# A recommendation model's forward pass: which tiles have their last embedding column fetched by SyncE

**Profile.** How to read it: one execution, slowest core, us unless ns; L and a number is a source line. 1 busy time by engine, 2 the same in 40 slices (tenths; PEclk the granted TensorE clock), 3 DMA queues, 4 the chain that set the end, 5 groups by cost and what they waited for, 6 DMA issues and landing times.

```text
span 531.6 us, 8152 instructions
## 1 busy us (share of the span) xinstructions
PE 446.1 (84%) x2262; PEld 235.5 (44%) x2262; DVE 155.5 (29%) x299; ACT 149.0 (28%) x334; POOL 386.0 (73%) x411
## 2 busy tenths in 40 slices
PE   6958968696896979879786997979689699998997
PEld 1225334352443535334343443535245254536686
DVE  2212403332141331403332141433214232342333
ACT  2404214230231422214240241323124131513422
POOL 5777777777777777777777777777777777777740
PEclk9998979799797998979899898989979799999999
DMA  8321121111111111111111111111111111111100
GB/s 265 114 44 27 29 78 27 28 30 25 28 28 27 30 27 28 28 26 29 28 27 28 28 28 28 29 26 30 26 28 30 25 30 28 28 28 29 25 22 3
DMA packets 19203, 19.55 MB, mean 37 GB/s; under 512 B 9520, under 2 KB 10547, under 8 KB 19145
## 3 DMA queue, kind: packets, MB, share of 16 engines
q0 software_dynamic: 13024, 13.36, 11.5%
q1 hardware_dynamic: 5714, 5.33, 3.2%
q10 hardware_dynamic: 420, 0.34, 0.2%
HBM read 18.99 MB, written 0.01 MB: 36 GB/s over the span
## 4 chain that ended last, share of the span: by engine, by line
POOL 56%; issue 21%; PE 17%; DMA 3%; ACT 1%; DVE 1%; POOLq 0%
POOL emb L301 55%; PE l_ps L747 6%; DMA emb<-table_dram,rows 3%; PE l_ps L755 3%; PE gram_ps L726 3%; POOL own L301 1%; PE tr_ps L688 1%; PE l_ps L738 1%; PE tr_ps L779 1%; PE l_ps L762 1%; ACT h L537 1%; DVE pairs L361 1%; PE tr_ps L709 0%; DMA first_sb<-first_dram 0%; PE tr_ps L784 0%
## 5 line engine op out<-in xcount | busy, mean ns | idle before, releaser
L301 POOL DMA_INDIRECT emb<-table_dram,rows x398 | 377.3, 948 | 124.3 <-issue 119.2
L747 PE MATMUL l_ps<-w_sb,feat 128*128 128x512 f32 x390 | 205.3, 677 | 1.3 <-DVE feat L347 0.9
L747 PEld LDWEIGHTS l_ps<-w_sb,feat 128*128 128x128 f32 x390 | 81.1, 218 | 105.1 <-issue 100.6
L688 PE MATMUL tr_ps<-ident_sb,emb 128*128 128x128 f32 x195 | 36.2, 309 | 56.0 <-DMA emb<-table_dram,rows 55.0
L380 DVE COPY gram_c<-gram_ps 32x432 f32<-32x432 f32 x60 | 36.6, 609 | 146.0 <-PE gram_ps L726 143.0
L688 PEld LDWEIGHTS tr_ps<-ident_sb,emb 128*128 128x128 f32 x195 | 25.3, 155 | 86.9 <-issue 77.6
L726 PEld LDWEIGHTS gram_ps<-slots 64*128 64x128 f32 x960 | 55.9, 188 | 15.3 <-issue 13.4
L726 PE MATMUL gram_ps<-slots 64*128 64x108 f32 x960 | 61.2, 277 | 1.1 <-DVE gram_c L380 1.0
L520 ACT COPY gram_c<-gram_ps 32x432 f32<-32x432 f32 x60 | 30.5, 509 | 109.7 <-PE gram_ps L726 109.0
L347 DVE COPY feat<-tr_ps 128x512 f32<-128x512 f32 (+2 forms) x33 | 16.1, 489 | 154.4 <-PE tr_ps L688 151.2
L500 ACT COPY feat<-tr_ps 128x512 f32<-128x512 f32 (+1 forms) x32 | 18.5, 577 | 129.1 <-PE tr_ps L688 128.2
(11 more groups left out here) (112 smaller groups left out, 211.4 us busy)
## 6 DMA issues: line engine op xcount, KB each, us to landing
own<-table_dram SPq DMA_DIRECT2D x1152, 0.2 KB
emb<-table_dram,rows POOLq DMA_INDIRECT x398, 2.4
w_sb<-ow_dram SPq DMA_DIRECT2D x3, 1024.0 KB, 9.6
w1p_sb<-ow_pairs_dram SPq DMA_DIRECT2D x1, 708.0 KB
w_sb<-ow_dram SPq DMA_DIRECT2D x1, 512.0 KB, 3.8
w_sb<-ow_dram SPq DMA_DIRECT2D x1, 256.0 KB, 12.2
idx_raw<-idx_dram ACTq DMA_DIRECT2D x1, 208.0 KB, 6.5
own<-table_dram,rows POOLq DMA_INDIRECT x9, 2.4
```

The lines of the kernel that those rows point to most:

```text
L301: pool.indirect_dma_start(out=pair_of(t, c // 2)[:, c % 2 * D:(c % 2 + 1) * D], out_offset=None, in_=table, in_offset=bass.IndirectOffsetO ...
L688: last = nc.tensor.transpose(tr_ps[:, n % 2, (k - a) * P:(k - a + 1) * P], pair_of(t, k), ident_sb[:])
L747: nc.tensor.matmul(l1_ps[t % 2][:], feat[t % 2][:, n - 1, :], w1_sb[:, n - 1, :], start=False, stop=False)
```

**Timings so far.**

- median of 3 runs: 533.0 us (532.75 to 533.71)
- profiled execution: 533.56 us, its span 531.6 us
- GpSimd (POOL) busy: 386.0 us, 73%, 411 instructions
- TensorE matmul (PE) busy: 446.1 us, 84%
- VectorE, ScalarE busy: 155.5 us, 149.0 us
- granted TensorE clock, mean: 0.929 of full speed
- chain that ended last: POOL 56%, issue 21%, PE 17%, DMA 3%

**Computes.**

```python
h = jax.nn.relu(dense @ dw1 + db1)
dense_emb = jax.nn.relu(h @ dw2 + db2)
sparse_emb = emb_tables[f_ids, sparse_idx]            # 26 gathers for each row of the batch
emb = jnp.concatenate([dense_emb[:, None, :], sparse_emb], axis=1)
inter = jnp.einsum('bfd,bgd->bfg', emb, emb)
pairs = inter[:, iu0, iu1]                            # 351 pairs
z = jnp.concatenate([emb.reshape(emb.shape[0], -1), pairs], axis=1)
z = jax.nn.relu(z @ ow1 + ob1)                        # 512
z = jax.nn.relu(z @ ow2 + ob2)                        # 256
z = jax.nn.relu(z @ ow3 + ob3)                        # 128
return z @ ow4 + ob4
```

**Modification.** The list OWN is another: the last column of tiles 2, 4, 6, 8, 10, 12, 14 and 15 is fetched by SyncE, instead of that of tiles 2, 4, 5, 7, 8, 10, 12, 13 and 15. All else follows from the list: GpSimd skips those columns (416 - 9 = 407 gathers before, 408 after), the counts that TensorE waits for, and SyncE's loop over 8 in place of 9 tiles of 128 rows.

```diff
 LAST = BATCHES[-1][0]
-OWN = [2, 4, 5, 7, 8, 10, 12, 13, 15]
+OWN = [2, 4, 6, 8, 10, 12, 14, 15]
 HELD = 32
```

**Predicted.** The prediction took GpSimd, issuing its row gathers, to bound the kernel. It added 1.25 us for one gather and 0.5 us for the order at the end to 533.0, giving 534.75, rounded to 534.7 us, range 533.9 to 535.6.

**Outcome.** Run time stayed within half a per cent, up by 0.29%.

| | before | after |
|---|---|---|
| median | 532.89 us (532.62 to 533.9, 10 runs) | 534.6 us (534.04 to 535.58, 10 runs) |
| ratio, 95% interval | | 1.0029 [1.0019, 1.0039] |
| span of the profiled execution | 531.6 us | 533.5 us |

What follows compares the result with a forecast made beforehand.

Steps and rivals of the forecast that it cites:

- one gather more: On GpSimd: the change gives one column back, 408 gathers in place of 407, costing 1.25 us.
- all on the path that sets the end: Claim that the 1.25 us of GpSimd's added gather falls wholly on the path that sets the kernel's end.
- the order at the end: Tiles 13 and 14: tile 14's gathers start 2.5 us later, tile 14 ends 1.25 us later; about 0.5 us left.
- 0.55 us wait: TensorE at 483.69: wait used up by the later transposes, leaving TensorE about 0.7 us behind the shifted gathers.
- The wait before the transposes at 513.70: TensorE near the end: a 0.22 us wait that takes back some of its 0.7 us delay, leaving about 0.5 us.
- The spacing: Spreading the listed tiles out: claimed to buy nothing, because GpSimd has no stall to remove.
- strongest opposite: GpSimd's 1.5 us of waits are stalls from neighbouring short tiles; spreading gives 532.8 us; chances: faster 0.04, within 0.2% 0.16.
- SyncE's fetches: SyncE's row fetches lose one tile of nine; claimed not to matter, as the kernel doesn't wait for them.
- A gather's landing time: Tile 14's eighth gather, at 458.67, lands some 2.4 us on, near 461.1, just where TensorE begins its transposes.

**Why the prediction was right.**

It forecast 534.7 us, slower, with a range of 533.9 to 535.6; measured were 534.6 us, 1.7 us above before.

**The main cause: GpSimd has one gather more, and its gathers follow one another at a fixed pitch.** The prediction priced it at 1.25 us, that pitch. Between the 21st and the last gather the traces with 408 gathers need 1.22 us more than those with 407. In times, the two kernels that add the gather and keep the old end (tile 5 alone taken out; the change with 13 in place of 14) took 534.04 and 534.03 us against 532.98, 1.06 and 1.05 us more; their ratios, 1.0011 [1.0002, 1.0021] and 1.0014 [1.0005, 1.0023], leave room for 0.1 to 1.2 us. The prediction put the gather "all on the path that sets the end"; that holds for the gathers up to tile 14, not for the last ones. After the change the chain that ended last leaves GpSimd at 460.88 us, at the eighth gather of tile 14, and TensorE waits for no gather behind it. In the two kernels with the old end it leaves GpSimd at 417 us, and part of their delay (0.7 us in each trace) is a longer stretch of low TensorE clock.

**The second cause: the order at the end.** The prediction said that tile 14's gathers start 2.5 us later, since six columns in place of eight have been left out by the end of tile 13, while tile 14 ends only 1.25 us later; that TensorE, which turned tile 14's first group at 461.13 without a wait, would now wait for it; and that 0.5 us would remain at the end. With 14 in place of 13 and no gather more the kernel took 533.81 us against 532.98, ratio 1.0016 [1.0007, 1.0025]. The wait is there, 1.37 us with the change and 0.36 us in that kernel (there TensorE came later out of the stretch of low clock before), and the last pairwise products start 0.61 us later behind the last gather than with the old end.

**The sum.** The two causes make 1.22 + 0.61 = 1.83 us by the traces. Two parts that the prediction didn't have nearly cancel: the first gathers are done 0.3 us earlier with eight tiles listed than with nine, and the stretch behind the last pairwise products takes 0.2 us more. That leaves the 1.7 us between the medians. Read along TensorE alone it comes out the same: tile 14's first group is turned 2.14 us later, since its eighth gather is the 366th in place of the 364th (2.5 us, less the 0.3 at the start); two waits for gathers further on give back 0.5 us; and the last stretch adds 0.2 us, 1.83 us in all between the two traces. That the forecast hit the median to 0.1 us is luck in part; that it was slower, and for these two causes, is not.

**What was mis-sized.** The 0.5 us for the order at the end came out as about 0.6, and two waits in it were read wrongly. The 0.55 us wait for a gather at 483.69, before the last group of tile 14, was taken as slack that a late TensorE would use up. It wasn't: the features behind it wait for ScalarE's copy of the group before as well (from 483.18 to 483.77 before), and start 1.29 us after that group's transposes with the wait (482.54 to 483.83) and 1.27 us after them without (484.63 to 485.90). TensorE was therefore 2.07 - 0.92 = 1.15 us behind the shifted gathers there, where the prediction had about 0.7. The wait before the transposes at 513.70 then gave back 2.07 - 1.66 = 0.41 us, more than its 0.22 us. The two errors cancel in part: 1.15 - 0.41 = 0.74 us is left between these two traces, where the prediction had 0.7 - 0.22, about 0.5.

**What did not matter.** The spacing. The prediction named as its strongest opposite that 1.5 us of GpSimd's waits on TensorE were stalls caused by neighbouring short tiles. With neighbours put back in the middle (4, 5, 7, 8 in place of 4, 6, 8, 10) the ratio was 1.0031 [1.0020, 1.0041], that of the change is 1.0029 [1.0019, 1.0039]; the gaps before gathers that the profile puts down to TensorE are 0.3 us long, as those that it puts down to nothing. SyncE's fetches did not matter either, but for the 0.3 us at the start that go with the length of their list: their last row fetch starts at 427.6 with the change and at 478.2 before, and in neither trace does TensorE's list of waits have one for a row fetched by SyncE.

**A gather's landing time** carried the argument on tile 14: 2.4 us from issue in both profiles, and 2.35 us for the one that released TensorE in the trace after. The Trainium skill, "DMA: Bandwidth & Descriptors", section "Anatomy of one DMA — SWDGE (gpsimd) path", gives about 2.0 us fixed plus the bytes divided by 436e3 for a DMA issued by GpSimd. For the 32,768 bytes of a gather (128 rows of 256 bytes) that is an estimate of 2.1 us; the traces show 2.4 us, a little more.

**What stays open.** The times alone don't tell the two causes apart sharply: the intervals of the change and of the kernels with the old end overlap at their edges (1.0019 to 1.0023). The split rests on the traces, one of each kernel: from GpSimd's last gather to the first of the last pairwise products three kernels with the old end took 4.73 to 4.92 us, three with the new end 5.42 to 5.47 us. How much of the 1.05 us of the kernels with one gather more and the old end is the gather, and how much TensorE's clock, isn't shown either. And the 0.2 us behind the last pairwise products has no explanation: from their first matmul to the start of ScalarE's last instruction it takes 12.66 and 12.71 us with nine tiles listed and 12.83 to 12.88 with eight.

**What to carry to other kernels.**

Where one engine issues at a fixed pitch and what it issues releases the rest, each instruction moved off it or back onto it is worth about its pitch (1.22 us here, at a pitch of 1.25); how the moved ones are spaced is worth nothing unless gaps longer than the usual one stand in the trace. What to count is the instructions ahead of the one that releases the end, not ahead of the last: here the eighth gather of tile 14. But near the end the order counts also at an equal number: leaving work out late lets earlier inputs arrive later, so place it before the inputs that the consumer takes without a wait. Before a short wait is booked as slack, look what else holds the next instruction: here a copy by another engine had the same due time.

**What the runs showed of the hardware that was not expected.**

In the first 20 us single gathers took up to 1.86 us in place of 0.94. The weights load then (373 GB/s in the mean from 5 to 15 us before), but they don't explain it: the gathers issued between 5 and 9 us, with the DMA engines fully busy, took 0.94 or 0.95 us in the trace before, and the longest, from 16.69 to 18.52, came when their share was down to 0.2. What does stand beside the longest gather is VectorE, which then prepares the row numbers of SyncE's fetches: before, in instructions of 0.75, 1.35, 0.75 and 0.75 us from 15.48 us on, of which the third (L338) ends at 18.39. In five traces of six the longest gather ends 0.12 or 0.13 us behind that third instruction. These instructions are shorter with eight tiles listed (1,024 row numbers) than with nine (1,152), and so is that gather, 1.65 or 1.66 us in three traces against 1.83 and 1.86 in two, and the 21st gather starts 0.3 us earlier. That VectorE holds GpSimd there is likely by this, but wasn't tried. In the sixth trace, with neighbours in the middle, the gather started before the long VectorE instruction (16.35 against 16.59), and the two gathers that took 1.83 and 1.18 us before took

```profile
16.35 1.02 POOL L301 DMA_INDIRECT emb<-table_dram,rows  x1 [0.30 <-issue]
17.67 0.97 POOL L301 DMA_INDIRECT emb<-table_dram,rows  x1 [0.30 <-issue]
```

so that its last gather, the 408th, started at 512.33 us, earlier than the 407th of the kernel before at 512.38. The 21st gather started between 29.10 and 30.29 us in the six traces, and GpSimd carried that offset unchanged to the end. An offset of up to 1.2 us is as large as the effect under study: two traces of such kernels have to be lined up behind the start before their ends are compared.

After TensorE's wait of 3.5 to 4.0 us for the third group of tile 12 the granted clock from 420 to 424 us was 0.50 to 0.66 of full speed in all six traces, and the ten feature matmuls (128x512) behind it took 5.78 to 6.92 us, against 4.55 to 4.56 us for the same ten at full clock in tile 14. From 424 to 428 us the clock was 1.00 in three traces and 0.74 to 0.86 in three, so this one stretch moved TensorE by up to 1.1 us between kernels that do the same work there.
